# Third stage of a transformer layer: first product in float32r pieces, statistics of two tiles at once

### What does this kernel compute?

```python
def _L0_ffn_ref(x, W_base, b_base, A_s, B_s, A_r, B_r, W_router, b_router):
    base_out = einsum('bsd,df->bsf', x, W_base) + b_base
    shared_out = einsum('bsr,rf->bsf', einsum('bsd,dr->bsr', x, A_s), B_s)
    gates = softmax(einsum('bsd,de->bse', x, W_router) + b_router, axis=-1)
    topk_w, topk_i = top_k(gates, 2)
    w_per_e = sum(topk_w[..., None] * one_hot(topk_i, E), axis=2)
    h = einsum('bsd,edr->bser', x, A_r)
    hw = h * w_per_e[..., None]
    return base_out + shared_out + einsum('bser,erf->bsf', hw, B_r)
...
x = x + _L0_attn_ref(_layernorm(x), W_attn, W_out, b_out)   # 16 heads, 4 key/value heads
x = x + _L0_ffn_ref(_layernorm(x), ...)
```

### What was edited?

The transposed rows and `wf` are each split in a float32r high half and a float32r rest, and the first product becomes three float32r products (high x high, high x low, low x high). ScalarE's copy out of the bank writes the high half; VectorE subtracts it from the bank to give the low half (`set_low`). The weights are split once, by ScalarE and GpSimd, late in the second stage. One statistics instruction reads two tiles interleaved, so that the even and odd elements' figures are those of the two tiles, and the aggregates go. The copy of the shared columns to `hw` moves from VectorE to ScalarE.

```diff
...
         masks_sb = sb("masks_sb", [P, E * 2 * E])
-        stats = sb("stats", [P, 4, 6])
-        moments = sb("moments", [P, 4, 2])
+        set_stats = sb("set_stats", [P, 2, 6])
         var_eps = sb("var_eps", [P, 4])
         rstd = sb("rstd", [P, 4])
         neg_half = sb("neg_half", [P, 2])
...
         wo = [probs[:, 2 + e, :, :].rearrange("p a (b n) -> p (a b) n", n=D) for e in range(2)]
+        wf_h, wf_l = (a.rearrange("p (c n) -> p c n", n=NF) for a in (
+            k3[2][:, 0:DC * NF], q3[4][:, :, :].rearrange("p h t -> p (h t)")[:, 0:DC * NF]))
+        xt_h, xt_l = (q3[e][:, :, :].rearrange("p q (f c n) -> p q f c n", f=FSET, c=DC) for e in range(2))
         negm = sb("negm", [P, 4, TPB])
         den = sb("den", [P, 4, TPB])
         lnden = sb("lnden", [P, 2, TPB])
...
         c_xhat = sem("c_xhat")
         c_xt = sem("c_xt")
         c_xts = sem("c_xts")
+        c_xth = sem("c_xth")
+        c_hs = sem("c_hs")
+        c_wf_high = sem("c_wf_high")
+        c_wf_low = sem("c_wf_low")
         c_ff = sem("c_ff")
         c_gate = sem("c_gate")
         c_shifted = sem("c_shifted")
...
         def real(k):
             return not isinstance(k, int) or 0 <= k < SETS
-        def set_statistics(dve, k, q, u):
-            slot = FSET * q + u
-            nc.vector.bn_stats(stats[:, slot, :], xs[:, FSET * k + u, :]).then_inc(c_norm, 1)
-        def set_aggregate(dve, k, q, u):
-            slot = FSET * q + u
-            if not isinstance(k, int) or k >= 2:
-                dve.wait_ge(c_xhat, FSET * (k - 2) + u + 1)
-            dve.wait_ge(c_norm, 2 * FSET * k + FSET + u)
-            dve.sem_inc(apart, 1)
-            nc.vector.bn_aggr(moments[:, slot, :], stats[:, slot, :]).then_inc(c_norm, 1)
+        def set_statistics(dve, k, q):
+            if k >= 2:
+                dve.wait_ge(c_xhat, FSET * (k - 1))
+            nc.vector.bn_stats(set_stats[:, q, :],
+                               xs[:, FSET * k:FSET * (k + 1), :].rearrange("p t d -> p d t")).then_inc(c_norm, 1)
         def set_variance(dve, k, q):
             slots = slice(FSET * q, FSET * (q + 1))
-            dve.wait_ge(c_norm, 2 * FSET * (k + 1))
-            nc.vector.tensor_scalar(var_eps[:, slots], moments[:, slots, 1], EPS, None,
-                                    ALU.add).then_inc(c_var, 1)
+            dve.wait_ge(c_norm, k + 1)
+            nc.vector.tensor_scalar(var_eps[:, slots], set_stats[:, q, :].rearrange("p (t k) -> p t k", k=3)[:, :, 2],
+                                    1.0 / D, EPS, ALU.mult, ALU.add).then_inc(c_var, 1)
         def set_norm(act, k, q, u):
             slot = FSET * q + u
...
             nc.gpsimd.tensor_tensor(minus[:, slots], rstd[:, slots], neg_one[:, :],
                                     ALU.mult).then_inc(c_minus, 1)
             pool.wait_ge(c_minus, k + 1)
-            nc.gpsimd.tensor_tensor(centre[:, slots], moments[:, slots, 0], minus[:, slots],
+            nc.gpsimd.tensor_tensor(centre[:, slots], set_stats[:, q, :].rearrange("p (t k) -> p t k", k=3)[:, :, 1],
+                                    minus[:, slots],
                                     ALU.mult).then_inc(c_rstd, 1)
         def set_copy(act, k, q):
             act.wait_ge(c_xt, FREE + k + 1)
             act.wait_ge(c_ff, FREE + k - 1)
-            nc.scalar.copy(xhat_t[:, FSET * q:FSET * (q + 1)].rearrange("p f c n -> p (f c n)"),
-                           ps[:, bank_cxt, :]).then_inc(c_xts, 1)
+            nc.scalar.copy(xt_h[:, q], ps[:, bank_cxt, :].rearrange("p (f c n) -> p f c n", f=FSET, c=DC)
+                           ).then_inc(c_xth, 1)
+        def set_low(dve, k, q):
+            dve.wait_ge(c_xth, k + 1)
+            nc.vector.tensor_tensor(xt_l[:, q], ps[:, bank_cxt, :].rearrange("p (f c n) -> p f c n", f=FSET, c=DC),
+                                    xt_h[:, q], ALU.subtract).then_inc(c_xts, 1)
         def set_transpose(pe, k, q):
...
                     if n in (UNITS - 13, UNITS - 9, UNITS - 5, UNITS - 2):
                         k = (UNITS - 13, UNITS - 9, UNITS - 5, UNITS - 2).index(n)
                         set_rstd(pool, k, k % 2)
+                    if n == UNITS - 14:
+                        pool.wait_ge(c_wf_high, 1)
+                        nc.gpsimd.tensor_tensor(wf_l, wf[:, :, :], wf_h, ALU.subtract).then_inc(c_wf_low, 1)
                 divide(BLOCKS - 1)
                 low_context(BLOCKS - 1)
...
                         high_context(pb - 1)
                     if n + LEAD - 1 < UNITS and summed(n + LEAD - 1):
                         sum_exp(n + LEAD - 1)
+                    if n == UNITS - 15:
+                        nc.scalar.copy(wf_h, wf[:, :, :]).then_inc(c_wf_high, 1)
                     if n in (UNITS - 11, UNITS - 7, UNITS - 3):
                         k = (n - UNITS + 11) // 4
                         for u in range(FSET):
...
                     if n in (UNITS - 16, UNITS - 12, UNITS - 8, UNITS - 4):
                         k = (n - UNITS + 16) // 4
-                        for u in range(FSET):
-                            set_statistics(dve, k, k % 2, u)
-                        for u in range(FSET):
-                            set_aggregate(dve, k, k % 2, u)
+                        set_statistics(dve, k, k % 2)
                         set_variance(dve, k, k % 2)
+                    if n in (UNITS - 5, UNITS - 1):
+                        k = (n - UNITS + 5) // 4
+                        set_low(dve, k, k)
                 for pb in range(BLOCKS, BLOCKS + QUAD + 1):
                     dve.wait_ge(b_proj, halves(BLOCKS - 1, 1) + pb - BLOCKS + 1)
                     if pb == BLOCKS + QUAD:
...
                     ff = ps[:, bank_ff + FSET * (k % ff_sets):bank_ff + FSET * (k % ff_sets + 1), :]
-                    h_shared, h_routed = ff[:, :, D:D + R], ff[:, :, D + R:D + NLR]
+                    h_routed = ff[:, :, D + R:D + NLR]
                     wide, pairs = [P, FSET, E], [P, FSET, E, E]
                     done = ngate * k
                     if real(k):
...
                         nc.vector.tensor_tensor(lg[:, q], ff[:, :, D + NLR:NF],
                                                 br_row[:, :].unsqueeze(1).to_broadcast(wide),
                                                 ALU.add).then_inc(c_gate, 1)
-                    if real(k + 4):
-                        set_statistics(dve, k + 4, q, 0)
                     if real(k):
                         dve.wait_ge(c_gate, done + 1)
                     if real(k - 1):
...
                     if real(k):
                         nc.vector.tensor_reduce(lmax[:, q], lg[:, q], AX.X, ALU.max).then_inc(c_gate, 1)
                     if real(k + 4):
-                        set_statistics(dve, k + 4, q, 1)
+                        set_statistics(dve, k + 4, q)
                     if real(k):
                         dve.wait_ge(c_gate, done + 2)
                         nc.vector.tensor_tensor(lexp[:, q], lg[:, q], lmax[:, q].unsqueeze(2).to_broadcast(wide),
                                                 ALU.subtract).then_inc(c_shifted, 1)
-                    if real(k + 4):
-                        set_aggregate(dve, k + 4, q, 0)
-                        set_aggregate(dve, k + 4, q, 1)
                     if real(k):
                         dve.wait_ge(c_exp, k + 1)
                         nc.vector.tensor_reduce(lsum[:, q], lexp[:, q], AX.X, ALU.add).then_inc(c_gate, 1)
...
                                                 ALU.mult).then_inc(c_gate, 1)
                     if real(k - 1):
                         add_paths(k - 1, 1 - q, 1)
+                    if real(k + 2):
+                        set_low(dve, k + 2, q)
                     if real(k):
                         dve.wait_ge(c_gate, done + 5)
...
                         nc.vector.tensor_tensor(above[:, q, :, :, 0, :], other, own, ALU.is_ge).then_inc(c_gate, 1)
                         nc.vector.tensor_tensor(above[:, q, :, :, 1, :], other, own, ALU.is_gt).then_inc(c_gate, 1)
-                        dve.wait_ge(c_ht, FREE + k - 1)
-                        nc.vector.tensor_copy(hw[:, q, :, 0:R], h_shared).then_inc(c_hw, 1)
                         dve.wait_ge(c_gate, done + 7)
                         both = above[:, q].rearrange("p f e c j -> p f (e c j)")
                         nc.vector.tensor_tensor(both, both, masks_sb[:, :].unsqueeze(1).to_broadcast(
...
                         nc.vector.scalar_tensor_tensor(out=wexp[:, q], in0=rank[:, q], scalar=float(TOP_K),
                                                        in1=gates[:, q], op0=ALU.is_lt,
                                                        op1=ALU.mult).then_inc(c_wexp, 1)
+                        dve.wait_ge(c_hs, k + 1)
                         dve.wait_ge(c_wexp, k + 1)
                         nc.vector.tensor_tensor(hw[:, q, :, R:NLR].rearrange("p f (e r) -> p f e r", r=R),
```

(12 more changed lines are left out.)

### What did one profiled run look like?

The page is one execution under the profiler, slowest core; times in us unless marked ns, Lnnn a source line. Parts: engine busy times, 40 slices in busy tenths (PEclk is TensorE's granted clock), DMA queues, the critical chain, the costliest instruction groups (busy, mean ns, idle before and its releaser), DMA issues. The chain is left out here.

```text
span 1217.6 us, 19594 instructions
## 1 busy us (share of the span) xinstructions
PE 1164.8 (96%) x5896; PEld 498.6 (41%) x5896; DVE 853.9 (70%) x1255; ACT 981.3 (81%) x2025; POOL 817.1 (67%) x844
## 2 busy tenths in 40 slices
PE   6885999999999999999999999999999999999897
PEld 5872223333333333333333333333333333333664
DVE  6987656777777777777777777777776777773586
ACT  3444778999999999999989899999999999998242
POOL 5770887777777777777777777777777777778220
PEclk9995989999999999999999999999999999999999
DMA  8853111111111111111111111111111111100011
GB/s 255 254 182 113 34 28 41 41 42 41 41 42 40 40 39 42 36 37 36 40 40 38 42 42 41 41 41 41 41 41 41 41 41 38 32 3 2 18 61 61
DMA packets 58361, 66.17 MB, mean 54 GB/s; under 512 B 25249, under 2 KB 35730, under 8 KB 58258
## 3 DMA queue, kind: packets, MB, share of 16 engines
q1 hardware_dynamic: 57698, 64.15, 18.8%
q10 hardware_dynamic: 560, 0.79, 0.2%
HBM read 49.17 MB, written 15.73 MB: 53 GB/s over the span
## 5 line engine op out<-in xcount | busy, mean ns | idle before, releaser
L1120 DVE TENSOR_REDUCE negm<-ps 128x1 f32<-128x1024 f32 x512 | 625.1, 1223 | 293.5 <-PE ps L913 293.5
L842 POOL TENSOR_TENSOR key_sums<-key_sums,probs 128x512 f32<-128x512 f32 x384 | 490.4, 1277 | 222.1 <-ACT probs L1082 212.2
L1082 ACT ACTIVATE probs<-ps 128x512 f32<-128x512 f32 x1024 | 558.4, 603 | 80.8 <-PE ps L928 75.0
L941 PE MATMUL ps<-probs,values 128*64 128x512 f32 x2048 | 554.7, 620 | 1.2 <-ACT probs L1082 0.8
L1032 ACT ACTIVATE ps<-ps,negm 128x1024 f32<-128x1024 f32 x256 | 279.7, 1093 | 12.9 <-DVE negm L1120 12.9
L913 PE MATMUL ps<-k,q 48*128 48x512 f32 x1024 | 259.8, 507 | 20.3 <-ACT ps L1032 17.4
L913 PEld LDWEIGHTS ps<-k,q 48*128 48x128 f32 x1024 | 97.4, 188 | 432.5 <-issue 253.1
L928 PE MATMUL ps<-q,k 50*128 50x512 f32 x1024 | 209.3, 405 | 0.3 <-ACT probs L1082 0.2
L941 PEld LDWEIGHTS ps<-probs,values 128*64 128x64 f32 x2048 | 107.6, 136 | 161.0 <-ACT probs L1082 94.8
L965 PE MATMUL ps<-wo_h,late 128*128 128x256 f32 x512 | 123.6, 307 | 0.0
L839 POOL TENSOR_TENSOR key_sums<-probs 128x512 f32<-128x512 f32 x64 | 81.6, 1275 | 54.1 <-ACT probs L1082 54.1
(11 more groups left out here) (88 smaller groups left out, 901.1 us busy)
## 6 DMA issues: line engine op xcount, KB each, us to landing
q<-qk_parts SPq DMA_DIRECT2D x384, 64.0 KB, 2.4
qk_parts<-late SPq DMA_DIRECT2D x16, 512.0 KB, 3.9
k<-qk_parts SPq DMA_DIRECT2D x64, 128.0 KB
k<-qk_parts SPq DMA_DIRECT2D x64, 64.0 KB
q<-shift_rows SPq DMA_DIRECT2D x256, 2.0 KB
out_dram<-values SPq DMA_DIRECT2D x16, 256.0 KB, 2.1
xs<-in_L_attn_x_dram SPq DMA_DIRECT2D x7, 512.0 KB, 6.0
probs<-in_x_dims_dram SPq DMA_DIRECT2D x5, 512.0 KB, 5.5
```

Of the source, the lines that this page charges most:

```text
L842: nc.gpsimd.tensor_tensor(total, total, new, ALU.add).then_inc(b_sum, 1)
L941: mm = nc.tensor.matmul(ps[h * DV:(h + 1) * DV, bank_ctx, :], values[:, rows, g * DV:(g + 1) * DV], probs[:, n % RING, h, :], start=(kt == ...
L1082: nc.scalar.activation(probs[:, n % RING, h, :], ps[:, bank_scores(n, h), :], ACT.Exp).then_inc(b_exp2, 1)
L1120: nc.vector.tensor_reduce(negm[:, pb % 4, j % TPB:j % TPB + 1], ps[:, bank:bank + 2, :], AX.XY, ALU.max, negate=True).then_inc(b_max, 1)
```

### How long did it take before?

| what | value |
|---|---|
| median time | 1220.28 us |
| profiled execution, its time | 1219.84 us |
| its span | 1217.6 us |
| granted clock of TensorE, mean | 0.977 |
| busy of the span: PE, DVE, ACT, POOL | 1164.8, 853.9, 981.3, 817.1 us |
| 1160 to 1170 us, busy: PE, DVE, ACT, POOL | 9.95, 8.64, 5.30, 2.89 us (granted clock 1.00) |
| 1120 to 1130 us, busy: PE, DVE, ACT, POOL | 7.28, 3.06, 5.70, 8.01 us |
| statistics of 256 elements (L662), mean | 417 ns |
| aggregate (L671), mean | 182 ns |
| shared columns' copy (L1274), mean | 184 ns |
| path addition (L1214), mean | 413 ns |
| ScalarE's copy of the transposed rows (L704), mean | 572 ns |
| GpSimd on 128x512 (L842), mean | 1276 ns |
| float32r matmuls of 256 columns (L965), at full clock | three in 0.36 us |

### What was predicted before the run?

TensorE was taken to bound the third stage, VectorE nearly as full; sets going from 4.45 to about 4.7 us in 14 sets, +0.5 for splitting weights, -0.5 at entry: 1220.3 + 3.5 = 1223.8, predicted 1224 us, range 1214 to 1231.

### Faster or slower?

The edit cost 0.58% of the run time.

| | before | after |
|---|---|---|
| median time, 7 runs each | 1218.08 us | 1227.11 us |
| lowest to highest | 1217.15 to 1221.63 | 1224.76 to 1229.16 |
| ratio, 95% interval | | 1.0058 [1.0046, 1.0071] |
| profiled execution: time, span | 1219.84, 1217.6 us | 1225.42, 1223.6 us |

The change costs 0.6%: by the ratio some 7 us (5.6 to 8.7 by its interval). The two medians stand 9.0 us apart, more than that interval allows; the text goes by the ratio. The third stage was meant to have less to do on TensorE, and has: the windows view of 40 us in its middle shows it, first for the kernel before, then for the changed one (columns: stretch; length, then busy time and instructions of PE, PEld, DVE, ACT, POOL; granted clock; DMA share; GB/s).

The account below looks back on a forecast made before the run.

Parts of the forecast that it names:

- What bounds the stage before: Third stage before the change: the chain of waits goes through TensorE alone, 4.45 us for a set of two tiles.
- VectorE is nearly as full: Third stage before the change: VectorE takes 4.33 us from one set's weighted columns to the next, almost TensorE's 4.45.
- TensorE's saving: First product, third stage: 2.52 us becomes about 1.9 as twelve float32r passes, so TensorE alone needs some 3.8 a set.
- The subtraction's price: Third stage, VectorE: subtracting 512 elements from the bank adds some 0.68 us, scaled up from 0.54 for 384.
- The lap: Third stage, weighted columns through TensorE, ScalarE, second addition, subtraction and gate's tail: 4.6 to 4.85 us, likely 4.7.
- slack ahead of the addition: Third stage, before VectorE's second path addition: up to 0.25 us of slack, shortening the way across the engines.
- VectorE's own lap: Third stage: VectorE's own work per set, with about 0.3 us waiting for ScalarE's exponential, stays near 4.5 to 4.6 us.
- The sum: Whole kernel: 1220.3 us plus 3.5 gives 1223.8; predicted 1224 us.
- slower by over 0.5%: Whole kernel: the outcome that the changed kernel is slower by more than 0.5%, given a chance of 0.30.
- The gain of 0.5 us from the first products: Entry of the third stage: the first products there give back about 0.5 us.
- The weights' split on GpSimd: Late second stage: splitting the weights (GpSimd some 1.9 us, ScalarE 0.9) costs about 0.5 us, as GpSimd's key sums close it.
- The way to the other side: Third stage: VectorE's laps overlap better than counted, TensorE keeps 3.9 to 4.1 us a set; time ends near 1213 us.

Follow-up runs that it names:

- the half with no cost: Of the change only two-tile statistics and ScalarE's copy of the shared columns, float32 first product kept, against the kernel before: 1219.77 us, ratio 0.9997 [0.9983, 1.0011].

### Why the prediction named the right lap and came out short

**The main cause.** The changed kernel took 1.0058 [1.0046, 1.0071] times the time of before because VectorE's subtraction of the low halves (0.68 us, 0.60 from its start to the next) went into a lap across TensorE, ScalarE and VectorE: weighted columns `hw`, TensorE's transposes, ScalarE's copy, second product, path additions, the subtraction (new), the gates' tail, `hw` of the next set. Before, this lap could have run in 4.14 us, and TensorE's own work of 4.41 us a set hid it; now it takes 4.82 us, 4.14 + 0.60 + 0.07 for one more semaphore wait in front of `hw`. Leaving the subtraction out brought the lap to 4.21 us and the time to 1.0006 [0.9993, 1.0018] of before; putting it behind `hw`, outside the lap, brought 4.57 us and 1.0027 [1.0010, 1.0043]; cutting 0.5 us of other VectorE work from each set (statistics over 16 columns) left the lap at 4.82 us and the time at 1.0063 [1.0046, 1.0080].

**What bounds the stage before: right, with VectorE's part misread.** The prediction said that TensorE sets the pace. With the leaner statistics and the moved copy alone, and the float32 product, the kernel took 0.9997 [0.9983, 1.0011] of the time of before. That VectorE is nearly as full was read from 4.33 us between its `hw` of one set and the next, and that reading doesn't hold: 4.33 us is TensorE's own pace in every other set (4.33 and 4.45 in turn), which VectorE follows, and VectorE was busy for 33.44 of 40 us.

**TensorE's saving: there, too large in the estimate, and worth nothing.** Twelve passes of 374 columns were put at 1.9 us in place of 2.52, from 0.12 us for 256 columns; scaled by the columns, that figure gives 2.1. Every third pass starts 0.51 to 0.52 us after the last in the trace, so a pass takes 0.172 us and twelve take 2.06. The saving was 0.46 us a set and not 0.6, and it came out as idle time of TensorE, so the slip did not touch the forecast. The Trainium skill ("TensorE: Matmul & The Clock Gate", section "Wait — 56ns, not 53.3ns?") gives N ÷ 2.4 GHz and about 2.5 ns from one warm matmul to the next, an estimate of 158 ns for 374 columns; the trace has 172 ns where every pass loads other weights, and the measurement decides.

**The subtraction's price: its length right, its cost in the lap 0.08 us less.** 0.68 us were scaled up from 0.54 for 384 elements, and 0.684 us is the mean of the 14 instructions of the third stage. But the next instruction starts 0.60 us after it starts, and without it the lap was 0.61 us shorter. By the Trainium skill ("VectorE: DVE Perf Modes", the section on the TRN2 errata) a float32 addition of N elements takes (N+151)/0.96 ns, an estimate of 691 ns for 512; the trace, with one operand in the bank, agrees within 1%.

**The lap: the right one, mis-sized by 0.1 us.** The prediction took the 4.33 us from `hw` to `hw`, added 0.68 for the subtraction, took off 0.15 for the shared columns' copy that VectorE no longer makes and up to 0.25 of slack ahead of the addition, and chose 4.7 us. The lap was 4.82. The failed term is the 0.15: the copy stood on VectorE between the comparison and the mask's product, where the product has to wait for the comparison anyway. From the second comparison's start to the product's it was 0.26 us in both kernels (1161.60 to 1161.86 before, 1168.47 to 1168.73 after), so taking the copy off gave 0. The wait for the moved copy even added 0.07 us before `hw`, in all six programs that have it; with the products alone, and the copy left on VectorE, the lap was 4.74 us, though there VectorE's own row of instructions is as long as the lap. The slack in front of the addition was 0.20 us, inside what was said: from the end of `hw` to the second addition it was 2.35 us before and 2.15 after. With this slack the sum would have given 4.66; 0.15 and 0.07 were missing in it, and the subtraction's 0.08 was too much.

**VectorE's own lap: right.** It was put at 4.5 to 4.6 us, though its terms, taken from 4.33 us, add up to 4.67, with 0.3 us of waiting for ScalarE's exponential. The wait was 0.28 us, and with the subtraction behind `hw`, where VectorE's row and this wait are the whole chain, the lap was 4.57 us.

**The sum: short.** +3.5 us were forecast for the change and some 7 measured; the likeliest time given was 1224 us, the measured median 1227.11, inside the range of 1214 to 1231, but on the side of "slower by over 0.5%", which had a chance of 0.30. By the traces, with a lap counted from the first gate instruction of one set to that of the next: laps 4 to 14 cost 4.41 us (0.40 each, where 0.25 were forecast; 0.04 of the difference is that the mean before was 4.41 and not 4.45). The gain of 0.5 us from the first products came as 0.32. The first three laps cost 1.87 us, where nothing beyond 0.25 each was forecast. Some 1.1 to 1.3 us of that go with a fall of TensorE's clock in the second lap: with the short statistics, where it did not fall, that lap took 4.82 us and not 5.89, and the three together 13.30 and not 14.60. The last stretch, from the last `lg` to the end, was 0.68 us longer, and no run explains it. The weights' split on GpSimd cost 1.55 us of the end of the second stage and not 0.5: its 1.77 us found little idle time to vanish in, as in the kernel before GpSimd had waited only 0.17 and 0.16 us in the 13 us from 1101.42 on, and the one wait of 1.05 us behind these 13 us did not shrink but was 1.28 us in the changed kernel. With the split on VectorE the stretch went back from 29.89 to 28.38 us; that the whole time follows was not shown (1.0058 [1.0042, 1.0075]).

**The way to the other side: did not happen.** It had VectorE's laps overlap better and TensorE keep 3.9 to 4.1 us a set. The lap across engines is 4.21 us even without the subtraction, so better overlap of the sets could not have reached that.

The Trainium skill ("Perfetto Trace Analysis", section "Identifying the Most-Contended Engine") advises optimising the engine with the highest occupancy first. In the middle of the third stage of the changed kernel that is VectorE, 34.11 of 40 us; TensorE, which the page judges by its weight loads and not by matmul time, has 28.30 of loads (and 33.69 of matmuls). Here the measurement decides otherwise: with 0.5 us less of VectorE's work per set (30.83 of 40 us) the laps stayed at 4.82 us.

### What carries over to other kernels?

Where two engines pass sets to each other in order, write down the laps beside the engines' sums: start from an instruction, go through every engine that must answer before its next set's instance can start, and add up. Here 0.60 us of new work inside the longest lap cost 0.61 us, and 0.5 us taken off outside it gave nothing, so the first question is where in program order the work stands; moved behind the lap's last instruction, the same subtraction cost 0.25 us a set less, until another lap (VectorE's own) was the longest. A lap that another engine's work hides has to be read without its waits: 4.14 us here, not the 4.33 from `hw` to `hw`. And an instruction that fills a wait is not a saving when it goes: price it from start to start of its neighbours.

### What did the runs show of the hardware that was not expected?

**After a gap of 1.8 us TensorE's clock was at its lower level for most of the next lap.** After the third stage's first products TensorE waits for the first `hw`. In the changed kernel this wait was 1.84 us, and in the windows view of the 3.5 us from 1146.00 TensorE's granted clock was 0.56, that is mostly the lower of its two levels (1.2 GHz):

```profile
1145.19 0.47 PE L1357 MATMUL ps<-id,hw 128*113 128x128 f32 x2 [1.84 <-DVE hw L1303]
```

```profile
1146.00:1149.50 3.50, 3.48 (x11) 3.05 (x11) 2.44 (x12) 1.83 (x6) 1.07 (x3) 0.56 0.00 0
```

The same was seen in the other two profiled executions with such a gap (1.85 us with the weights' split on VectorE, 1.80 us with the products alone), and each had a second lap of 5.89 or 5.90 us. In those with a shorter one (0.80 and 0.86 us with the float32 product, 1.29 without the subtraction and with it moved, 1.36 with short statistics) the clock was 1.00 over the same part of the stage and no lap was over 4.82. In the run with the subtraction moved:

```profile
1146.40 0.47 PE L1357 MATMUL ps<-id,hw 128*113 128x128 f32 x2 [1.29 <-DVE hw L1301]
```

```profile
1146.00:1150.00 4.00, 3.38 (x20) 3.11 (x21) 3.62 (x16) 2.13 (x6) 1.08 (x3) 1.00 0.00 0
```

The Trainium skill ("TensorE: Matmul & The Clock Gate", section "What's actually happening") says that the clock has these two states and that the recent activity of the engine chooses between them. The trace shows the two levels and a fall behind an idle stretch; no run here varied the engine's activity alone. Three executions on one side and five on the other show that the two go together, not the cause: the gap was not varied by itself, and there is one execution of each kernel.

**The time of one execution goes with the clock early in the second stage.** The program up to the last 16 units is the same in all eight kernels, but the first key sum of the last block but one came between 1095.98 and 1103.18 us. Between 120 and 210 us the granted clock was 0.99 in the earliest, 0.91 to 0.95 in the four between 1096.93 and 1099.68 and 0.89 in the three from 1102.80 on, and from 210 us to the key sum it was 1.00 in all. The two go together; what lowered the clock wasn't looked for. Here the windows of the products alone (key sum at 1095.98) and of the statistics and copy alone (1102.80):

```profile
150.00:180.00 30.00, 26.27 (x124) 8.29 (x122) 18.58 (x18) 24.98 (x54) 27.41 (x27) 1.00 0.12 29
```

```profile
150.00:180.00 30.00, 26.91 (x108) 8.18 (x108) 17.23 (x18) 22.86 (x48) 25.59 (x26) 0.85 0.17 42
```

So spans of single executions mislead here (1221.0 us for the products alone, 1220.9 for the half with no cost), while the laps inside the stage repeat to about 0.01 us from set to set.
